# Graph attention over 4096 nodes: normalisation moved from VectorE to ScalarE, mask work and signs dealt out anew in the prologue

### Which function is being tuned?

```python
h = jnp.maximum(_layernorm(x, axis=-1), 0.0)      # x: 4096 x 128
Wh = h @ W                                        # W: 128 x 128
s1, s2 = Wh @ a1, Wh @ a2
e = leaky_relu(s1[:, None] + s2[None, :], 0.2)    # 4096 x 4096
att = softmax(where(adj > 0, e, -9e15), axis=1)
out = x + elu(att @ Wh)
```

### Which lines change?

ACT normalises groups 1 to 7 as x * rstd + offset, where DVE writes the negated mean and POOL multiplies it by rstd. DVE's moments and statistics of a group are taken after its product. The coding and masks of halves 0 to 3 are spread over the loop's steps g = 1 to 6, directly behind the product. DVE now makes the signs of the blocks of groups 2, 3, 6 and 7 of output group 0 (16 instead of 8) and none of output group 1. s1 and the extremes of s2 are turned behind half 1 instead of half 3, in another PSUM bank.

```diff
-    ACT_SIGNS = S - DVE_SIGNS
+    ACT_SIGNS = HS - DVE_SIGNS
-        PA = [PA0[:, :], PT[:, 0, :]]
-        PB = [PB0[:, :], PT[:, 1, :]]
+        PA = [PA0[:, :], TP[:, :]]
+        PB = [PB0[:, :], PR[:, :]]
+        PX = PT[:, 0, :]
...
+            def shift_rows(w):
+                pool.wait_ge(minus_mean_ready, w)
+                pool.wait_ge(rstd_ready, w + 1)
+                pool.tensor_tensor(offset[:, slots(w)], offset[:, slots(w)], rstd[:, slots(w)],
+                                   ALU.mult).then_inc(offset_ready, 1)
...
+                if w:
+                    dve.tensor_reduce(offset[:, slots(w)], mv[:, slots(w), 0:1], AX.X, ALU.max,
+                                      negate=True).then_inc(minus_mean_ready, 1)
...
+            def negate_s2(g):
+                dve.wait_ge(s12_ready, g + 1)
+                dve.tensor_reduce(minus_s2[g], s12[:, slots(g), 1:2], AX.X, ALU.max,
+                                  negate=True).then_inc(minus_ready, 1)
...
             for g in range(G):
-
                 scale_rows(g)
-                if g + 3 < G:
-                    normalise(g + 3)
+                if g == 1:
+                    code_edges(0, 0)
+                if g == 2:
+                    dve.wait_ge(row_done, 2)
+                    dve.tensor_copy(s1row[:, GC:2 * GC], p_row[1]).then_inc(row_stored[1], 1)
+                    code_edges(0, 1)
+                if g == 3:
+                    negate_s2(2)
+                    negate_s2(3)
+                    first_signs(2, 2)
+                if g == 4:
+                    first_signs(3, 2)
+                    dve.wait_ge(dve_signs, DVE_SIGNS)
+                    masks(0, 0)
+                if g == 5:
+                    masks(0, 1)
+                    code_edges(0, 2)
+                if g == 6:
+                    negate_s2(6)
+                    code_edges(0, 3)
+                    first_signs(6, 3)
+                if g + 1 < G:
+                    read_s12(g + 1)
...
+            negate_s2(7)
...
-            last_signs(0, ACT_SIGNS, S)
...
+            first_signs(7, 4)
+            dve.wait_ge(dve_signs, 2 * DVE_SIGNS)
             masks(0, 2)
             masks(0, 3)
...
             dve.sem_inc(sums_read, 1)
+            code_edges(0, 4)
+            masks(0, 4)
             dve.wait_ge(turned, 1)
...
+            dve.wait_ge(e_ready, 1)
+            add_sums(0, 0)
+            code_edges(0, 5)
+            masks(0, 5)
...
-            code_edges(0, 4)
-            masks(0, 4)
...
-            code_edges(0, 5)
-            masks(0, 5)
-            dve.wait_ge(e_ready, 1)
-            add_sums(0, 0)
             add_sums(0, 1)
...
-            last_signs(1, ACT_SIGNS, S)
...
+            def normalise(w):
+                act.wait_ge(offset_ready, w)
+                if w >= HR:
+                    act.wait_ge(h_transposed, w - HR + 1)
+                for b in range(B):
+                    s = w * B + b
+                    act.activation(h_sb[:, w % HR, b, :], x_sb[:, s, :], ACT.Identity, bias=offset[:, s:s + 1],
+                                   scale=rstd[:, s:s + 1]).then_inc(h_act_ready, 1)
+
             store_hT(0)
+            normalise(1)
+            factors(0)
             store_hT(1)
+            normalise(2)
+            high(0)
             act.wait_ge(row_done, 1)
             act.activation(s1row[:, 0:GC], p_row[0], ACT.Copy).then_inc(row_stored[0], 1)
-            for g in range(G):
+            store_hT(2)
+            act.wait_ge(row_stored[0], 1)
+            signs(0, 0, 2)
+            for g in range(1, G):
                 factors(g)
                 if g + 2 < G:
+                    normalise(g + 2)
+                high(g)
+                if g + 2 < G:
                     store_hT(g + 2)
...
-                signs(0, g * 3, g * 3 + 1)
-                high(g)
...
+                h, k = divmod(g, G // H)
+                signs(0, h * HS + 2 * k, h * HS + 2 * k + 1)
+                signs(0, h * HS + 2 * k + 1, h * HS + 2 * k + 2, 1 if k + 1 < G // H else 1 + DVE_SIGNS)
...
-            signs(1, 0, 12)
+            signs(1, 0, 8)
             act.wait_ge(e_ready, 1)
             for b in range(RT):
                 scale_sums(0, b, True)
-            signs(1, 12, 20)
+                signs(1, 8 * (b + 1), 8 * (b + 2))
             scale_sums(0, RT, True)
-
-            signs(1, 20, ACT_SIGNS - 1)
-            signs(1, ACT_SIGNS - 1, ACT_SIGNS, 1 + DVE_SIGNS)
+            signs(1, 24, S)
...
-                    if first and r == R - 1:
+                    if first and r == 1:
+                        pe.wait_ge(prod_ready, G - 1)
                         pe.wait_ge(mm_step, 2)
                         pe.wait_ge(s12_ready, G)
```

More of the change, by code:

```diff
@@ L124, in build @@
         s1T = sb("s1T", [S - ROWS * B, P], f32)
-        minus_s2 = sb("minus_s2", [P, DVE_SIGNS], f32)
+        offset = sb("offset", [P, S], f32)
+        minus_s2 = [stats[:, g, 0:B] for g in range(G)]
         s1_dram = nc.dram_tensor("s1_rows", [S - ROWS * B, P], f32, kind="Internal")
@@ L131, in build @@
         e_bias = sb("e_bias", [P, 2], f32)
-        u08 = sb("u08", [P, 2, S], f32)
         E = sb("E", [P, 2, S], f32)
@@ L190, in build @@
         h_ready = sem("h_ready")
+        minus_mean_ready = sem("minus_mean_ready")
+        offset_ready = sem("offset_ready")
+        h_act_ready = sem("h_act_ready")
         h_transposed = sem("h_transposed")
@@ L345, in invert_std @@
                                    ALU.pow).then_inc(rstd_ready, 1)
-            for w in range(AHEAD):
+            def shift_rows(w):
[3 more added lines that the diff above has]
+                                   ALU.mult).then_inc(offset_ready, 1)
+            invert_std(0)
+            for w in range(1, AHEAD):
                 invert_std(w)
-            for g in range(G):
+                shift_rows(w)
+            for g in range(G - 1):
+                pool.wait_ge(high_ready, g + 1)
+                pool.tensor_tensor(y_half(g, 1), prod[:, g % RING], y_half(g, 0), ALU.subtract).then_inc(y_ready, 1)
                 if g + AHEAD < G:
                     invert_std(g + AHEAD)
-                if g + 1 < G:
-                    pool.wait_ge(high_ready, g + 1)
-                    pool.tensor_tensor(y_half(g, 1), prod[:, g % RING], y_half(g, 0), ALU.subtract).then_inc(y_ready, 1)
+                    shift_rows(g + AHEAD)
             pool.wait_ge(s1T_ready, 1)
@@ L390, in row_stats, with normalise_first @@
                 dve.tensor_reduce(veps[:, slots(w)], mv[:, slots(w), 1:3], AX.X, ALU.add).then_inc(veps_ready, 1)
[L392 to L395, removed]
+                if w:
+                    dve.tensor_reduce(offset[:, slots(w)], mv[:, slots(w), 0:1], AX.X, ALU.max,
+                                      negate=True).then_inc(minus_mean_ready, 1)
+            def normalise_first():
+                dve.wait_ge(rstd_ready, 1)
                 for b in range(B):
-                    s = w * B + b
-                    dve.tensor_scalar(h_sb[:, w % HR, b, :], x_sb[:, s, :], mv[:, s, 0:1], rstd[:, s:s + 1],
+                    dve.tensor_scalar(h_sb[:, 0, b, :], x_sb[:, b, :], mv[:, b, 0:1], rstd[:, b:b + 1],
                                       ALU.subtract, ALU.mult).then_inc(h_ready, 1)
@@ L433, in scale_rows, with first_signs @@
                                   out[:, :, :, D:C].to_broadcast([P, B, 2, D]), ALU.mult).then_inc(prod_ready, 1)
[L435 to L439, removed]
+            def negate_s2(g):
+                dve.wait_ge(s12_ready, g + 1)
+                dve.tensor_reduce(minus_s2[g], s12[:, slots(g), 1:2], AX.X, ALU.max,
+                                  negate=True).then_inc(minus_ready, 1)
+            def first_signs(g, negated):
+                dve.wait_ge(minus_ready, negated)
+                dve.wait_ge(row_stored[0], 1)
+                for s in range(g * B, (g + 1) * B):
+                    dve.tensor_scalar(T8[:, 1, s, :], s1row[:, 0:GC], minus_s2[g][:, s - g * B:s - g * B + 1], float(EDGE), ALU.is_lt,
                                       ALU.mult).then_inc(dve_signs, 1)
@@ L448, in _ @@
             row_stats(0)
+            row_moments(1)
+            row_stats(1)
+            normalise_first()
             dve.wait_ge(w_loaded, 16)
@@ L455, in _ @@
             dve.tensor_reduce(Wext[:, D:D + 2], wa_prod, AX.X, ALU.add).then_inc(wa_step, 1)
-            normalise(0)
             dve.wait_ge(ssq_done, 1)
@@ L466, in _ @@
             dve.tensor_tensor(Wext[:, 0:D], W_sb[:, :], scale[:, :].bitcast(f32), ALU.mult).then_inc(wext_ready, 1)
-            row_moments(1)
-            row_stats(1)
-            normalise(1)
+            row_moments(2)
+            row_stats(2)
             dve.wait_ge(s2_spread, 1)
@@ L475, in _ @@
             dve.tensor_scalar(shift[:, 2:3], shift[:, 0:1], ALPHA, LOG_SCALE, ALU.mult, ALU.add).then_inc(shift_ready, 1)
+            read_s12(0)
             for a in range(2):
```

(78 more changed lines are left out.)

### What did one profiled run look like?

The page is one execution under the profiler, slowest core; times in us unless marked ns, Lnnn a source line. Parts: engine busy times, 40 slices in busy tenths (PEclk is TensorE's granted clock), DMA queues, the critical chain, the costliest instruction groups (busy, mean ns, idle before and its releaser), DMA issues.

```text
span 306.0 us, 6302 instructions
## 1 busy us (share of the span) xinstructions
PE 262.0 (86%) x2160; PEld 222.2 (73%) x2160; DVE 259.9 (85%) x520; ACT 188.3 (62%) x332; POOL 34.9 (11%) x34
## 2 busy tenths in 40 slices
PE   3746445776598999999999999999999999999992
PEld 1534443645386888888888888888888888888881
DVE  4699899943984999889979987997899789879993
ACT  2277766674219578877887787777778877400110
POOL 2245644001100000100100010001001000100000
PEclk9997776859589999999999999999999999999998
DMA  7996000670694989978887888788878879600000
GB/s 228 426 437 289 0 3 0 238 313 2 229 389 156 364 300 357 357 291 296 315 289 266 323 315 323 268 332 315 332 261 306 308 274 308 274 0 2 34 19 23
DMA packets 7523, 73.16 MB, mean 239 GB/s; under 512 B 902, under 2 KB 1556, under 8 KB 3028
## 3 DMA queue, kind: packets, MB, share of 16 engines
q1 hardware_dynamic: 6624, 69.47, 60.3%
q0 software_dynamic: 736, 3.42, 3.3%
q10 hardware_dynamic: 148, 0.07, 0.1%
HBM read 70.85 MB, written 2.11 MB: 238 GB/s over the span
## 4 chain that ended last, share of the span: by engine, by line
PE 72%; DVE 18%; issue 4%; ACT 2%; POOL 1%; DMA 1%; ACTq 0%; DVEq 0%
PE PA L947 19%; PE PB L951 19%; PE PT L951 17%; PE PT L947 17%; DVE scratch L398 5%; DVE V L409 3%; DVE stats L383 2%; DVE BT L417 2%; DVE WhM L432 2%; ACT T_mem L790 1%; POOL rstd L344 1%; DVE T_mem L438 1%; DMA x_sb<-in_x 1%; DVE mv L388 1%; ACT WhM L799 1%
## 5 line engine op out<-in xcount | busy, mean ns | idle before, releaser
L790 ACT ACTIVATE T_mem<-s1row,s (+1 forms) x240 | 151.1, 709 | 0.8 <-issue 0.2
L947 PE MATMUL PA<-Y,V 128*128 128x258 f16 x512 | 122.8, 283 | 15.3 <-DVE WhM L550 8.2
L951 PE MATMUL PB<-Y,BT 128*128 128x258 f16 x512 | 122.7, 284 | 0.0
L947 PE MATMUL PT<-Y,V 128*128 128x258 f16 x512 | 113.7, 272 | 0.0
L951 PE MATMUL PT<-Y,BT 128*128 128x258 f16 x512 | 113.6, 273 | 0.0
L409 DVE TENSOR_SCALAR V<-adj_sb 128x2048 uint8<-128x2048 int32 x64 | 80.0, 1250 | 13.4 <-PE PT L951 8.8
L947 PEld LDWEIGHTS PA<-Y,V 128*128 128x128 fp8e4 x512 | 52.2, 102 | 25.5 <-issue 16.3
L951 PEld LDWEIGHTS PB<-Y,BT 128*128 128x128 fp8e4 x512 | 51.4, 100 | 9.3
L947 PEld LDWEIGHTS PT<-Y,V 128*128 128x128 fp8e4 x512 | 50.1, 98 | 7.3
L951 PEld LDWEIGHTS PT<-Y,BT 128*128 128x128 fp8e4 x512 | 49.5, 97 | 7.5
L417 DVE TENSOR_TENSOR BT<-V,T_mem 128x512 int32<-128x512 int32 x64 | 45.6, 713 | 2.1 <-ACT T_mem L790 1.5
(11 more groups left out here) (98 smaller groups left out, 153.2 us busy)
## 6 DMA issues: line engine op xcount, KB each, us to landing
adj_sb<-in_adjT SPq DMA_DIRECT2D x30, 2048.0 KB, 7.7
adj_sb<-in_adjT SPq DMA_DIRECT2D x4, 1024.0 KB, 10.9
x_sb<-in_x SPq DMA_DIRECT2D x8, 256.0 KB, 5.2
out<-scratch POOLq DMA_DIRECT2D x7, 256.0 KB, 3.3
s1row<-s_rows POOLq DMA_DIRECT2D x1, 1536.0 KB, 11.9
out<-scratch SPq DMA_DIRECT2D x4, 64.0 KB, 2.6
BT<-in_W ACTq DMA_DIRECT2D x1, 64.0 KB, 3.0
BT<-in_a ACTq DMA_DIRECT2D x2, 0.5 KB
```

Source lines behind the costliest of these rows:

```text
L790: act.activation(T8[:, (w + 1) % 2, s, :], s1row[:, bass.ds(w * GC, GC)], ACT.Sign, bias=s12[:, s, 1:2]).then_inc(signs_ready, count)
L947: return nc.tensor.matmul(PA[b % 2][:, 0:2 * C], fp8_slot(V, r, s % HS), Y[:, s, 0, :], start=s == 0, stop=s == S - 1)
L951: return nc.tensor.matmul(PB[b % 2][:, 0:2 * C], fp8_slot(BT, r, s % HS), Y[:, s, 1, :], start=s == 0, stop=s == S - 1)
```

### How long did it take before?

| | before |
|---|---|
| median of 3 runs | 306.89 us |
| profiled execution, its own time | 307.66 us |
| its span in the trace | 306.0 us |
| PE busy | 262.0 us (86%) |
| DVE busy | 259.9 us (85%) |
| ACT busy | 188.3 us (62%) |
| POOL busy | 34.9 us (11%) |
| mean granted PE clock | 0.941 |

### Faster or slower?

The kernel now needs 4.1% less time.

The changed kernel takes 294.0 us (median of 4 runs, 293.24 to 296.6) against 306.82 us before (median of 4 runs, 306.76 to 307.44); the ratio is 0.9587, 95% interval 0.9533 to 0.964.

The account below looks back on a forecast made before the run. DVE was taken to set the pace up to the first halves, then TensorE from about 99 us. Group 0's halves finishing about 19 us earlier gave 306.9 - 19 = 288 us, range 283.5 to 294.

Parts of the forecast that it names:

- the second pause: TensorE's 6.7 us wait before the fifth half of group 0 (73.5 to 80.2 us), forecast to go with another slow half.
- the first pause of PE: TensorE's 3.84 us wait before group 0's second halves, forecast to go, as their masks end near 56.5 us.
- the slow half: Half of group 0 run at the lower clock after a pause: near 6 us against 3.5 us at full clock.
- the forecast start of group 1: Second output group on TensorE: forecast to begin near 79.5 us instead of 98.8 us, about 19 us earlier.
- The normalisation on ACT: In the loop: DVE loses 28 of 32 normalisations, about 14 us; ACT gains 28 operations, 8.7 us at most.
- The risk named on the other side: ACT: two 1283 ns table loads in each of seven groups add 18 us, about 308 us; slower given 0.03.

### Why the prediction missed: the second pause went, the first did not

The prediction was 288 us, range 283.5 to 294; the median of 294.0 us lies at its upper edge, and of the forecast gain of 19 us 12.8 us came. The direction and the place were right: all of it is won ahead of output group 1. Of its two steps there, the one on the first pause of PE (ahead of half 2) failed, and the one on the second pause (ahead of half 4) came true for a reason that it did not name.

**What made the kernel faster.** The main cause is the early turn of s1 and of the extremes of s2. Before, PE did these transposes behind half 3, and DVE stood idle for 8.94 us until they came; only then did it code and mask halves 4 and 5 and add the sums that free PE's banks, so PE paused for 6.7 us and then ran slow. With the transposes moved behind half 1 in the kernel before, and nothing else, it took 298.06 us instead of 307.19 us: 9.1 us. The changed kernel with the late turn and DVE's old order behind it put back took 303.97 us instead of 294.0 us; so all the rest of the change brings 3.2 us by itself.

The prediction said that this pause of 6.7 us and the slow half after it would go, and they went: the four last halves of group 0 took 14.7 us at full clock, where 14 us were forecast. But it gave as the reason that ACT scales the first sums after eight signs instead of twelve and that DVE adds them earlier. In the kernel before with the early turn alone both stayed as they were, and the pause was gone all the same. The wait for the transposes, which is what went, the prediction does not name, so this half of the gain came in part by luck. What DVE's new order would bring without the early turn was not run; the coding and masks of half 5, which stood ahead of the sums, took 2.7 us, so by an estimate from these rows it is that much at most.

**The step that failed.** The prediction took ACT and DVE to need about 4.6 us for a group, all through the loop, put the last product near 50 us and let the pause ahead of half 2 vanish with its slow half. From the second product to the fourth the steps did take 4.68 and 4.66 us, but from the fourth on they took 6.2, 6.6, 5.0 and 6.5 us, and the last product started at 54.82 us, as late as before (55.05 us). Three times in these steps DVE's new signs and masks met a subtraction of POOL: four signs took 3.52 and 3.49 us instead of 1.67 us, a mask 2.45 us instead of 0.69 us, 5.4 us in all. The same was to be read in the trace before, in which that mask took 2.58 us at 46.26 us, beside a POOL subtraction that began at 46.23 us, and the normalisations of a group 2.2 and 4.0 us instead of 1.1 us; the prediction used their mean of 533 ns as if it were DVE's own cost, though at 1.11 us for four the 28 would take 7.8 us and not 14. With POOL's subtractions replaced by memsets of 1 us the last product started 3.7 us earlier, the pause shrank from 4.83 to 2.55 us, and the kernel took 290.01 us instead of 294.0 us.

In the traced execution the sum closes: a last product 5 us late and a slow half of 2.6 us move the forecast start of group 1 from 79.5 us to 87.1 us; it was 87.74 us. That execution took 296.6 us; how much of the 2.6 us is in the others, no trace shows. The forecast also set the start of group 1 before at 98.8 us, where the trace has 99.51 us, so its own 79.5 us was a gain of 20 us and not 19.

The page SBUF — State Buffer of the Trainium skill says, in the section Who interferes with whom, that DVE in a two-port mode, or with two inputs in SBUF while GpSimd reads SBUF, is blocked by a GpSimd instruction that came first and not slowed in proportion. This trace agrees: signs (tensor_scalar) and masks (tensor_tensor) both waited out POOL's subtraction, 5.4 us in three meetings; in which mode the signs ran is not to be seen in it. It agrees in the finer point too: beside a memset, which reads nothing, the mask took its 0.69 us, while four signs took 2.46 us instead of 1.67 us.

**The normalisation on ACT.** It was forecast to take DVE off the path. It was needed but did not bring DVE's end forward: with the normalisation given back to DVE the kernel took 301.79 us, 7.8 us more, and the last product started at 59.77 us. Between its second and its last product DVE lost 10.6 us of normalisations, and got in their place 8.7 us of signs (3.7 us of it held by POOL), 0.8 us of negations and 1.4 us more of waiting. The prediction counted eight signs more, but twelve now lie ahead of the last product, where before there were none: the eight of before stood behind it. The size on ACT was set too low as well: one normalisation took 481 ns and not 310 ns (28 took 11.4 us and not 8.7 us). Four in a row took 1.64 us, and where ACT did not wait it kept within 4.7 us for a group. The page ScalarE: Activation LUTs of the Trainium skill gives, in the section What ACT_TABLE_LOAD costs, 186 ns and 0.833 ns per column for an ACTIVATE whose scale and bias are constants, and about 93 ns more for each of the two that is an operand with one value per partition: 479 ns for 128 columns, an estimate. The trace agrees with 481 ns.

**The start.** The first product came at 13.26 us instead of 17.05 us, but the second at 21.14 us, as before (21.25 us), since DVE then waited 2.08 us for ACT. The first halves were forecast near 46.5 us and came at 48.68 us, but five matmuls later PE was at full clock, where before the slow ones had lasted from 49.7 to 55 us, so these halves ended near 56.5 us as forecast. Two misses cancelled.

**The risk named on the other side** was a table load for Identity in each group, with a time of 308 us. There is one table load of 1283 ns in the whole trace, as before, so this did not come about.

### What carries over to other kernels?

When work is moved between engines, look for the order of waits on the engine that feeds the critical one: a small operation (two transposes) that the producer waits for can hold back much larger work that does not need it, and moving it alone was worth 9.1 us, while taking 28 normalisations off DVE was worth 7.8 us and only beside the rest of the change. Before a duration is used as an engine's cost, look at its single records: a group that takes 1.1 us in one step and 2.2 or 4.0 us in another is being held by somebody, and work put in its place can be held too. Lay new DVE work where POOL is idle, not only where DVE is.

### What did the runs show of the hardware?

In the changed kernel a POOL subtraction of 128x1032 elements held DVE's tensor_scalar and its two-input tensor_tensor by 1.8 us, whichever of the two it met; a POOL memset of the same elements held only the tensor_scalar, by 0.8 us. It also went the other way: a subtraction that began 0.08 us after a tensor_scalar of DVE (128x2048, 1.22 us) took 3.08 us instead of 2.08 us. After a pause of 4.83 us PE ran at a granted clock of 0.50 for 5.0 us and then at 0.98, and after one of 3.84 us in the kernel before it was slow too (0.52 over 5.5 us). After pauses of 3.57 and 2.55 us it stayed at 1.00. The slow matmuls at the start of the first halves lasted over 5 us in the kernel before, where PE had waited 3.30 us ahead of them. In the changed kernel, where PE had transposed and projected group 7 right ahead of them (44.89 to 48.9 us), they lasted about 1 us, and in the same kernel with the late turn 4.1 us. That the slow half 2 comes and goes from run to run, and so explains the spread of the changed kernel from 293.24 to 296.6 us, is likely but was not shown.
